# A third PSUM bank for the gate and up products, and the normalised rows transposed into the query projection's bank

### Which function is being tuned?

```python
def fp4_linear(x, w):                       # x and w rounded to FP4 in blocks of 16
    return jnp.einsum('bsk,nk->bsn', fp4_quant_dequant(x), fp4_quant_dequant(w))

def attention(query, key_in, value, group_prob, mask, ...):      # 16 heads of 32
    q, k, v = (split_heads(y @ w + b) for y, w, b in ...)
    logits = einsum('bhqd,bhkd->bhqk', q, k) / sqrt(32) + (1 - mask) * -1e9
    attn = softmax(logits) * group_prob
    return merge_heads(einsum('bhqk,bhkd->bhqd', attn, v)) @ wo + bo

x = x + tanh(g_xattn) * attention(layernorm(x), ctx, ctx, fside, mask, ...)
xn = layernorm(x)
h = silu(fp4_linear(xn, w_gate)) * fp4_linear(xn, w_up)         # 512 -> 1408
x = x + tanh(g_ffn) * fp4_linear(h, w_down)                     # 1408 -> 512
```

### Which lines change?

The bank of the transposed normalised rows is dropped and becomes a third bank of gate and up products: chunk c goes to bank c mod 3, and waits for the multiply of chunk c-3. The normalised rows are transposed into `ps_p`, after the four copies that read the query projection out of it. The call lists of SyncE, GpSimd, ScalarE, VectorE and TensorE are put in a new order, both the one for the steps ahead of tile 0 (`else`) and the other. Two views of banks that nothing used are dropped.

```diff
--- before.py
+++ after.py
@@ -111,12 +111,11 @@
             return stack.enter_context(nc.semaphore(name))
 
 
-        ps_f = [stack.enter_context(nc.psum_tensor(f"ps_f{i}", [P, 512], F32)) for i in range(2)]
+        ps_f = [stack.enter_context(nc.psum_tensor(f"ps_f{i}", [P, 512], F32)) for i in range(3)]
         ps_s = [stack.enter_context(nc.psum_tensor(f"ps_s{i}", [P, 512], F32)) for i in range(2)]
         ps_p = stack.enter_context(nc.psum_tensor("ps_p", [P, 512], F32))
         ps_a = stack.enter_context(nc.psum_tensor("ps_a", [P, 512], F32))
         ps_d = stack.enter_context(nc.psum_tensor("ps_d", [P, 512], F32))
-        ps_t = stack.enter_context(nc.psum_tensor("ps_t", [P, 512], F32))
 
 
 
@@ -285,9 +284,6 @@
         XQ_N, HQ_N = 7, 10
         PARTS = 5
 
-        ht_bank = [y[:, :].bitcast(F16).rearrange("p (m r) -> p m r", r=P) for y in (ps_t, ps_t, ps_f[1])]
-        xq_bank = ps_f[0][:, :].bitcast(F16).rearrange("p (m r) -> p m r", r=P)
-
         g_banks = [y[:, :].bitcast(F16).rearrange("p (m r) -> p m r", r=P) for y in (ps_f[1], ps_f[0])]
         d_banks = [y[:, :].bitcast(F16).rearrange("p (m r) -> p m r", r=P) for y in (ps_d, ps_f[1], ps_f[0])]
 
@@ -513,11 +509,11 @@
                                              src[32 * a:32 * a + 32, :, :]).then_inc(ks_in, 16)
 
                 if T.begun():
-                    loads(); side(); store(); keys(); queries(); hidden_t(); probs_t(0); probs_t(1)
+                    loads(); store(); keys(); queries(); hidden_t(); side(); probs_t(0); probs_t(1)
                     quantised_t()
                 else:
-                    side(); keys(); queries(); loads(); probs_t(0); probs_t(1); hidden_t(); store()
-                    quantised_t()
+                    keys(); queries(); hidden_t(); store(); side(); probs_t(0); probs_t(1); quantised_t()
+                    loads()
 
             run(sp, step)
             for i in range(4):
@@ -650,11 +646,11 @@
                                            khi[:, :, :], ALU.subtract).then_inc(k_low, 1)
 
                 if T.begun():
-                    softmax(0); softmax(1); softmax(2); mask_term(); queries_low(); hidden_parts(); norm1()
-                    norm2(); softmax(3); row_parts(); keys_values_low()
+                    softmax(0); softmax(1); softmax(2); queries_low(); hidden_parts(); norm1(); norm2()
+                    softmax(3); mask_term(); row_parts(); keys_values_low()
                 else:
-                    softmax(0); softmax(1); queries_low(); mask_term(); norm1(); norm2(); softmax(2)
-                    softmax(3); hidden_parts(); row_parts(); keys_values_low()
+                    softmax(0); queries_low(); norm1(); mask_term(); softmax(1); hidden_parts(); norm2()
+                    keys_values_low(); softmax(2); softmax(3); row_parts()
 
             run(po, step)
 
@@ -734,7 +730,7 @@
                     ac.wait_ge(f1_pe, F.at(NCH, c + 1))
                     if c >= 2 or (F + -1).begun():
                         ac.wait_ge(hm_ok, F.at(NCH, c - 1))
-                    act.activation(sg[:, c % 2, 0:w], ps_f[c % 2][:, 0:w], ACT.Silu, scale=un[:, 4:5])\
+                    act.activation(sg[:, c % 2, 0:w], ps_f[c % 3][:, 0:w], ACT.Silu, scale=un[:, 4:5])\
                         .then_inc(si_ok, 1)
 
                 def prob_hi(u):
@@ -794,7 +790,7 @@
                         ac.wait_ge(xt_pe, X.at(1, 1))
                         if (X + -1).begun():
                             ac.wait_ge(qp_pe, (X + -1).at(1, 1))
-                        act.activation(xTh[:, :, :], ps_t[:, :].rearrange("p (m r) -> p m r", r=P),
+                        act.activation(xTh[:, :, :], ps_p[:, :].rearrange("p (m r) -> p m r", r=P),
                                        ACT.Copy, scale=X_FACTOR).then_inc(xt_hi, 1)
 
                 def row_magnitude():
@@ -844,14 +840,14 @@
                                        ACT.Copy).then_inc(k_act, 1)
 
                 if T.begun():
-                    exps(0); weights(0); exps(1); weights(1); exps(2); exps(3); attention_hi(); queries()
-                    silu(0); hidden_magnitude(); silu(1); prob_hi(0); silu(2); silu(3); values_hi(); rows_hi()
-                    silu(4); prob_hi(1); context_hi(); weights(2); row_magnitude(); weights(3); silu(5); keys()
+                    exps(0); exps(1); exps(2); attention_hi(); exps(3); queries(); hidden_magnitude(); silu(0)
+                    prob_hi(0); weights(0); silu(1); silu(2); rows_hi(); prob_hi(1); silu(3); row_magnitude()
+                    values_hi(); silu(4); context_hi(); weights(1); weights(2); silu(5); keys(); weights(3)
                 else:
-                    exps(0); exps(1); exps(2); attention_hi(); hidden_magnitude(); weights(0); queries()
-                    silu(0); exps(3); prob_hi(0); weights(1); weights(2); rows_hi(); silu(1); row_magnitude()
-                    silu(2); context_hi(); silu(3); keys(); values_hi(); silu(4); silu(5); prob_hi(1)
-                    weights(3)
+                    exps(0); silu(0); exps(1); hidden_magnitude(); queries(); silu(1); attention_hi()
+                    weights(0); weights(1); exps(2); weights(2); rows_hi(); silu(2); context_hi(); prob_hi(0)
+                    silu(3); exps(3); silu(4); keys(); weights(3); values_hi(); prob_hi(1); row_magnitude()
+                    silu(5)
 
             run(ac, step)
 
@@ -1066,7 +1062,7 @@
                         ve.wait_ge(hq_step, (F + -2).at(HQ_N, HQ_N))
                     dst = h[:, F.ring(2), :].rearrange("p (j b) -> p j b", j=BLOCK)[:, :, 16 * c:16 * c + nb]
                     vec.scalar_tensor_tensor(
-                        dst, ps_f[c % 2][:, w:2 * w].rearrange("p (j b) -> p j b", j=BLOCK), un[:, 5:6],
+                        dst, ps_f[c % 3][:, w:2 * w].rearrange("p (j b) -> p j b", j=BLOCK), un[:, 5:6],
                         sg[:, c % 2, 0:w].rearrange("p (j b) -> p j b", j=BLOCK), ALU.mult, ALU.mult)\
                         .then_inc(hm_ok, 1)
 
@@ -1210,7 +1206,7 @@
                     if steps_of(T + 4):
                         ve.wait_ge(xt_hi, (T + 4).at(1, 1))
                         vec.scalar_tensor_tensor(
-                            xTl[:, :, :], ps_t[:, :].rearrange("p (m r) -> p m r", r=P), X_FACTOR,
+                            xTl[:, :, :], ps_p[:, :].rearrange("p (m r) -> p m r", r=P), X_FACTOR,
                             xTh[:, :, :], ALU.mult, ALU.subtract).then_inc(xt_lo, 1)
 
                 def values_f32():
@@ -1237,18 +1233,18 @@
 
                 if T.begun():
                     inverse(0); inverse(1); output(); hidden_scales(); inverse(2); attention_low(); h_values()
-                    h_row(); weights(0); rows_in(); weights(1); mult(0); middle(); h_rounding(); mult(1)
-                    h_to_grid(); rows_normal(); h_products(); middle_norm(); mult(2); prob_low(0); values_f32()
-                    normal2(); inverse(3); row_scales(); mult(3); x_values(); mult(4); maxima(0); values_low()
-                    x_rounding(); context_low(); prob_low(1); weights(2); x_to_grid(); maxima(1); weights(3)
-                    rows_low(); mult(5); x_products(); maxima(2); maxima(3)
+                    h_row(); rows_in(); h_rounding(); inverse(3); mult(0); middle(); h_to_grid(); rows_normal()
+                    h_products(); middle_norm(); mult(1); prob_low(0); weights(0); normal2(); weights(1)
+                    values_f32(); rows_low(); row_scales(); mult(2); x_values(); mult(3); maxima(0)
+                    x_rounding(); prob_low(1); x_to_grid(); maxima(1); values_low(); weights(2); maxima(2)
+                    context_low(); mult(4); x_products(); weights(3); maxima(3); mult(5)
                 else:
-                    weights(0); inverse(0); rows_in(); inverse(1); hidden_scales(); attention_low(); inverse(2)
-                    weights(1); weights(2); mult(0); h_row(); output(); rows_normal(); middle(); middle_norm()
-                    prob_low(0); normal2(); maxima(0); row_scales(); inverse(3); mult(1); x_values()
-                    h_values(); maxima(1); h_rounding(); mult(2); values_f32(); x_rounding(); weights(3)
-                    mult(3); prob_low(1); h_to_grid(); mult(4); context_low(); values_low(); x_to_grid()
-                    h_products(); rows_low(); x_products(); mult(5); maxima(2); maxima(3)
+                    hidden_scales(); mult(0); weights(0); inverse(0); inverse(1); mult(1); attention_low()
+                    rows_in(); weights(1); middle(); output(); mult(2); weights(2); rows_normal()
+                    middle_norm(); weights(3); inverse(2); normal2(); prob_low(0); inverse(3); maxima(0)
+                    values_f32(); maxima(1); row_scales(); x_values(); values_low(); rows_low(); prob_low(1)
+                    x_rounding(); maxima(2); h_values(); h_rounding(); mult(3); h_to_grid(); h_products()
```

(27 more changed lines are left out.)

### What did one profiled run look like?

One profiled execution on the slowest core, in us unless ns is written; L12 is line 12 of the kernel. 1 busy time (PEld: TensorE's weight loads), 2 busy tenths in 40 slices (PEclk: granted clock), 3 DMA queues, 4 the chain that ended last, 5 costly groups with the idle time before them and its releaser, 6 DMA issues.

```text
span 2249.2 us, 47873 instructions
## 1 busy us (share of the span) xinstructions
PE 1999.8 (89%) x16200; PEld 1136.9 (51%) x16200; DVE 2077.5 (92%) x4858; ACT 1279.4 (57%) x3430; POOL 1389.9 (62%) x1505
## 2 busy tenths in 40 slices
PE   0245899999999999999999999999999999999995
PEld 0234555555555555555555555555555555555442
DVE  6988899999999999999999999999999999999984
ACT  2456656665566555665566656565656656566520
POOL 2333576676766667666766667666676666766621
PEclk9956999999999999999999999999999999999997
DMA  7012445555555545555555545556454555545531
GB/s 254 14 33 50 88 101 96 110 111 101 99 102 106 118 89 103 104 111 102 101 101 105 120 94 102 100 111 115 95 110 90 117 110 101 101 98 105 99 64 35
DMA packets 700933, 222.98 MB, mean 99 GB/s; under 512 B 676752, under 2 KB 676752, under 8 KB 700688
## 3 DMA queue, kind: packets, MB, share of 16 engines
q1 hardware_dynamic: 700688, 219.93, 49.0%
HBM read 41.95 MB, written 16.78 MB: 26 GB/s over the span
## 4 chain that ended last, share of the span: by engine, by line
PE 46%; DVE 21%; SPq 12%; issue 6%; DMA 5%; POOL 2%; ACT 1%; DVEq 0%; POOLq 0%; ACTq 0%
PE ps_d L1262 7%; PE ps_d L1264 7%; PE ps_d L1263 7%; SPq L498 6%; PE ps_f L1262 6%; PE ps_f L1263 6%; PE ps_f L1264 6%; DMA ha<-hhl 5%; SPq L512 5%; DVE hsc L317 4%; PE ps_s L1357 2%; DVE h L325 1%; DVE h L1068 1%; DVE hhl L346 1%; DVE xn L1107 1%
## 5 line engine op out<-in xcount | busy, mean ns | idle before, releaser
L1262 PE MATMUL ps_f<-WGU,xqT 128*128 128x512 f16 (+1 forms) x1536 | 557.2, 363 | 36.1 <-DVE h L1068 35.8
L1263 PE MATMUL ps_f<-WGU,xqT 128*128 128x512 f16 (+1 forms) x1536 | 556.0, 362 | 0.0
L1264 PE MATMUL ps_f<-WGU,xqT 128*128 128x512 f16 (+1 forms) x1536 | 555.9, 362 | 0.0
L737 ACT ACTIVATE sg<-ps_f,un 128x256 f32<-128x256 f32 (+1 forms) x384 | 174.5, 454 | 594.8 <-PE ps_f L1264 594.0
L595 POOL TENSOR_TENSOR se<-se,gp 128x480 f32<-128x480 f32 x256 | 353.7, 1382 | 212.5 <-ACT se L769 212.5
L769 ACT ACTIVATE se<-se,nmax 128x120 f32<-128x120 f32 x1024 | 389.9, 382 | 64.1 <-DVE nmax L1089 63.1
L599 POOL TENSOR_TENSOR se<-se,rden 128x480 f32<-128x480 f32 x256 | 253.6, 991 | 234.6 <-DVE rden L1119 224.3
L1262 PE MATMUL ps_d<-WD,ha 128*128 128x512 f16 x704 | 268.2, 381 | 33.7 <-DMA ha<-hhl 33.6
L1263 PE MATMUL ps_d<-WD,ha 128*128 128x512 f16 x704 | 267.4, 380 | 0.0
L1264 PE MATMUL ps_d<-WD,ha 128*128 128x512 f16 x704 | 267.3, 380 | 0.0
L1262 PEld LDWEIGHTS ps_f<-WGU,xqT 128*128 128x128 f16 x1536 | 150.2, 98 | 195.3 <-DVE h L1068 52.3
(11 more groups left out here) (177 smaller groups left out, 4588.0 us busy)
## 6 DMA issues: line engine op xcount, KB each, us to landing
xin<-in_x SPq DMA_DIRECT2D x64, 256.0 KB, 3.0
qs<-qhi SPq DMA_DIRECT2D x512, 32.0 KB, 1.9
out_rows<-x SPq DMA_DIRECT2D x64, 256.0 KB, 2.7
qs<-qlo SPq DMA_DIRECT2D x256, 32.0 KB, 1.9
cx<-in_ctx SPq DMA_DIRECT2D x16, 240.0 KB, 3.5
mraw<-in_mask_BxSxS_ik SPq DMA_DIRECT2D x64, 60.0 KB, 2.6
gp<-in_fside_BxSxS SPq DMA_DIRECT2D x64, 60.0 KB, 2.8
ks<-khi SPq DMA_DIRECT2D x128, 30.0 KB, 1.9
```

Source lines behind the costliest of these rows:

```text
L737: act.activation(sg[:, c % 2, 0:w], ps_f[c % 2][:, 0:w], ACT.Silu, scale=un[:, 4:5])\
L1262: mm(out_, a[0], b[0], start=first, stop=False)
L1263: mm(out_, a[0], b[1], start=False, stop=False)
L1264: return mm(out_, a[1], b[0], start=False, stop=last)
```

### How long did it take before?

| | before |
|---|---|
| median of 3 runs | 2249.22 us (2246.22 to 2251.38) |
| profiled execution, its own time | 2251.02 us |
| its span in the profile | 2249.2 us |
| TensorE (PE) busy | 1999.8 us, 89% |
| VectorE (DVE) busy | 2077.5 us, 92% |
| ScalarE (ACT) busy | 1279.4 us, 57% |
| GpSimd (POOL) busy | 1389.9 us, 62% |
| TensorE clock granted, mean | 0.973 |

### What did the forecast say?

The prediction took TensorE to bound the steady part, VectorE hardly behind. Its terms, -31 for banks, -5 for transposes, +15 given back by VectorE's order and 0 for start-up, took 2249 to 2228 us, between 2200 and 2252.

### Faster or slower?

New time over old: 1.0128, so slower.

The changed kernel takes 2279.07 us in the median (2274.47 to 2280.60), beside 2250.30 us for the kernel before in the same runs: the ratio is 1.0128, with a 95% interval of 1.0107 to 1.0148. That is 29 us slower, where 2228 us was predicted.

A forecast was written before the change was run, and what follows sets the result against it.

The forecast's parts named there:

- What holds the steady part: 300 to 2180 us: bound by TensorE, idle 60 us of 1,880, with VectorE hardly behind, idle 85 us.
- -31 us: Steady part: TensorE's wait for the multiply freeing gate and up banks, 31 us, mostly goes with three banks.
- What the orders give back: Steady part: VectorE gives back +15 us through its order; its waits for the down product may grow.
- The two transposes: Steady part: TensorE's waits for hidden and normalised rows, 14 and 11 us, shrink through new orders, -5 us together.
- one multiply earlier: VectorE's steady order: normalised rows are made one multiply sooner, shortening TensorE's 11 us wait for them; no separate size.
- The start-up: Before 240 us, TensorE busy only 39.48 of 60 us: reordered weight jobs could not be priced, so 0.
- The shared bank: Normalised rows' transposes in the query projection's bank: added wait for four query copies, early in the step, priced at zero.
- The other side: Start delayed 10 us, steady tiles 0.3 us longer each, 19 us: about 2,278 us; chance of slower 0.20.

### Why was the prediction wrong?

**The main cause.** Two things happened. The third gate and up bank took away the wait that it was meant to take away and gained nothing by it, and the new call lists then made every tile 0.5 us longer. With the new banks and the old lists the kernel took 2257.35 us, with both 2279.07 us, beside 2250 us before: 7 of the 29 us lost come with the banks, 22 with the lists on top of them. (The new lists on the old banks took 2464.02 us, so this split holds in that order alone.) Window lines from 400 to 2150 us, before, with the banks alone, and after; the busy times are those of TensorE, its weight loads, VectorE, ScalarE and GpSimd:

```profile
400.00:2150.00 1750.00, 1696.21 (x13805) 953.25 (x13804) 1673.75 (x4104) 1059.42 (x2937) 1179.39 (x1289) 1.00 0.53 103
```

```profile
400.00:2150.00 1750.00, 1697.21 (x13801) 953.82 (x13800) 1669.37 (x4099) 1059.78 (x2936) 1176.51 (x1287) 1.00 0.53 103
```

```profile
400.00:2150.00 1750.00, 1674.65 (x13639) 938.85 (x13638) 1648.71 (x4042) 1036.05 (x2893) 1198.59 (x1272) 1.00 0.53 102
```

VectorE (the third busy figure) idles 76, 81 and 101 us, TensorE 54, 53 and 75 us. In the middle 56 tiles a tile takes 31.37, 31.42 and 31.87 us. VectorE's work for one is 30.0 us each time and TensorE's 30.4 to 30.5; what grew is the time in which they stand, on VectorE 1.37, 1.45 and 1.84 us a tile. The stops of VectorE that the trace lists sum to 39, 46 and 67 us; the rest of its idle time, 34 to 37 us, are short gaps between its own instructions and did not grow.

**What holds the steady part.** The prediction named TensorE first, with VectorE hardly behind, and counted TensorE's wait for the multiply that frees a bank as time to be won: -31 us, the largest term of its sum. This is the step that failed. With the banks alone, those 28 us of waiting fell below 3 us, just as foretold, and the kernel took 2257 us, 7 more than before: the wait came back as 39.0 us, up from 13.1, ahead of the down product, for hidden rows that VectorE finishes. The -31 us of the sum were 0 or worse. VectorE's stops are themselves partly for TensorE (25.8 us before for the down product, 10.2 for the scores), so the reading is that a loop through both engines sets the pace. No run shortened VectorE's work, so this loop is argued and not shown.

In the changed kernel not even the wait went: TensorE still stands 27.6 us for the multiply, nearly all of it ahead of the sixth and smallest chunk. First before, then after:

```profile
L1262 PE MATMUL ps_f<-WGU,xqT 128*128 128x256 f16 x220 | 60.3, 274 | 26.5 <-DVE h L1068 26.5
```

```profile
L1258 PE MATMUL ps_f<-WGU,xqT 128*128 128x256 f16 x218 | 59.9, 275 | 27.0 <-DVE h L1064 27.0
```

With two banks `f1(5)` waits for `mult(3)`, with three for `mult(2)`. But VectorE's new list has `mult(2)` behind `row_scales()`, just where `mult(3)` stood. The multiplies were moved back by one, and this used up what the third bank gave.

**What the orders give back.** The prediction set +15 us for it. From the banks alone to the changed kernel it was +22 us (2257.35 to 2279.07), although the start-up became 6 us shorter; in the steady part it was 28 us by these times and 32 in the profiles.

**The two transposes.** The transposes of the hidden and of the normalised rows were to come earlier and give 5 us. TensorE's wait for the hidden rows did fall, from 13.1 to 6.0 us, but that for the normalised rows grew from 9.0 to 29.1. The mask and gate loads, which were moved behind the hidden transpose, came too late for the mask term: GpSimd waited 152.9 us for them and VectorE stood 33.7 us at its row maxima. That the normalised rows come "one multiply earlier" was read from VectorE's list alone. They also need the variance to the power -1/2, which GpSimd makes and for which VectorE now stands 25.1 us (1.1 before).

**The start-up.** Put at 0, it gave 6.0 us (first hidden reduction at 244.5 us instead of 250.5).

**The shared bank.** Put at zero. With the banks alone TensorE's wait for the normalised rows was 8.5 us (9.0 before), so no cost of it is seen there; the 7 us of both bank moves together were not split.

**The other side.** The prediction's adverse case was 2278 us: 10 us from a later start, and 0.3 us a tile in which TensorE waits more for VectorE. That is the time that came, but only its second part did: the tiles cost 0.55 us each over all 63, and the start came 6 us earlier. So the number matched by luck.

**What of the lists it is.** None of the single moves that were tried explains it. Moving the mask and gate loads back took the mask stop away and gave 2273.03 us; moving one of VectorE's multiplies into the stop for the power gave 2275.07 us, both together 2276.76 us; TensorE's old list gave 2273.92 us. The ratios of these four to the kernel before, 1.0108 to 1.0117, lie within the interval of the changed kernel, 1.0107 to 1.0148. Each time another stop of VectorE appeared or grew. Larger steps back made it much slower, as the lists depend on each other: 2348.53 us with VectorE's first multiplies put back and the loads early (83.0 us of waits for ScalarE), 2488.51 us with VectorE's whole old list. The wait of `f1(5)` for `mult(2)`, and the new lists of ScalarE and GpSimd, were not tried by themselves.

Why the power comes late is narrowed down by the traces, but not shown. Ahead of it GpSimd makes the low part of the query rows and the scales of the hidden rows. From the start of the first to the end of the power it takes 6.5 us before and 6.6 after (medians of 54 tiles), so it is not slower. But it starts 7.6 us ahead of the normalisation before and 6.8 us after, and the time left over at the end falls from 1.1 us to 0.1. It starts late because it waits for ScalarE's copy of the query rows, before and after:

```profile
L642 POOL TENSOR_TENSOR qlo<-p,qhi 128x512 f16<-128x512 f32 x55 | 132.4, 2408 | 1.9
```

```profile
L638 POOL TENSOR_TENSOR qlo<-p,qhi 128x512 f16<-128x512 f32 x55 | 75.5, 1374 | 84.1 <-ACT qhi L813 84.1
```

ScalarE's new list has a group of exponentials, `exps(3)`, between `attention_hi()`, at which it waits for TensorE, and `queries()`, which makes this copy; the old one had none there. No kernel with ScalarE's list changed was run.

### What carries over to other kernels?

Where two engines are both over 95% busy in the steady part, price a wait of one by what the other could do with a shorter tile: here 28 us of TensorE's waits were worth nothing with VectorE at 30.0 us of work in 31.4. When a buffer is added, see in the new order which instruction frees it: a later one can use up the gain. Split a change that moves buffers and orders together, and run the buffers alone first. When a call is moved, follow each of its consumers over all engines to the next stop, since a load put behind a 3.4 us transpose stopped a third engine two steps away.

### What did the runs show of the hardware?

VectorE and GpSimd hold each other up, and which one loses goes by which starts first. In each tile GpSimd raises a variance to the power -1/2 (`rstd`) at about the time at which VectorE puts the hidden rows on the FP4 grid (`hhl<-ha,h`, from two inputs in SBUF). In the kernel before, the power starts 0.14 us ahead and takes 0.57 us, so in 49 of 54 tiles. In the changed kernel it often starts at the same moment and takes 2.05 us (about 2.0 in 29 of 54 tiles), and VectorE, which needs it next, stands 0.54 us. GpSimd and VectorE of the kernel before, then of the changed one:

```profile
1144.16 0.57 POOL L583 TENSOR_TENSOR rstd<-mv,mhalf 128x1 f32<-128x1 f32 x1
```

```profile
1144.30 1.61 DVE L341 SCALAR_TENSOR_TENSOR hhl<-ha,h 128x1408 f16<-128x1408 f32 x1
```

```profile
1026.94 2.06 POOL L579 TENSOR_TENSOR rstd<-mv,mhalf 128x1 f32<-128x1 f32 x1
```

```profile
1026.95 1.61 DVE L337 SCALAR_TENSOR_TENSOR hhl<-ha,h 128x1408 f16<-128x1408 f32 x1
1029.10 0.55 DVE L1103 TENSOR_SCALAR xn<-xin,mv,rstd 128x512 f32<-128x512 f32 x1 [0.54 <-POOL rstd L579]
```

Over all eleven kernels, every power that starts 0.04 to 0.5 us ahead of this instruction takes 0.56 to 0.57 us (124 of them), and every one that starts less than 0.02 us ahead, or up to 0.3 us behind, takes 1.95 to 2.06 us (65); between 0.02 and 0.03 us both occur.

With the mask and gate loads moved back in the changed kernel, only 4 of 54 powers are held up so. There VectorE holds up two of GpSimd's operations on the hidden scales instead, in most tiles to 1.9 and 1.7 us from about 0.4 (in the kernel before one of them, to 1.6 us), and the power, at 0.56 us, still ends too late.

It goes the other way too. With the power taken ahead of the hidden scales (and the loads moved back), GpSimd's addition of 128x512 starts 0.15 us ahead of VectorE's f16 product and takes 1.26 us, and the product 2.60 us; in the changed kernel the product starts first and takes 1.62 us, and the addition 2.58. That kernel took 2320.54 us, and 2273.03 us with the loads moved back alone: 0.74 us more for a tile, beside the 0.98 us by which the product got longer.

The Trainium skill, "SBUF — State Buffer", section "Who interferes with whom", says that a VectorE instruction with two inputs in SBUF contends with a GpSimd instruction that reads SBUF, and that the order of issue decides who is blocked. The durations above agree with it.
